# Router sums in four column quarters, and weighted sums that alternate array halves, in the context stage of a two-layer decoder

### What is the reference?

```python
def _L1_xattn_ref(q, k, v, Wq, bq, Wk, bk, Wv, bv, Wo, bo):
    query = q @ Wq + bq
    key_p = k @ Wk + bk
    value = v @ Wv + bv
    scores = jnp.einsum('bqd,bkd->bqk', query / jnp.sqrt(jnp.float32(D)), key_p)
    attn = jax.nn.softmax(scores, axis=-1)
    out = jnp.einsum('bqk,bkd->bqd', attn, value)
    return out @ Wo + bo
...
x = _layernorm(x + _L1_xattn_ref(x, ctx_1024, ctx_1024, ...), axis=-1)
...
# at the head of _L1_ffn_ref: N = 8192 tokens, E = 8 experts, K = 2 picks, hidden width 512
logits = jax.nn.relu(x @ rw1 + rb1) @ rw2 + rb2
vals, ids = jax.lax.top_k(logits, K)
probs = jax.nn.softmax(vals, axis=-1)
m = jax.nn.one_hot(ids_f, E, dtype=jnp.int32)
pos = jnp.cumsum(m, axis=0) - 1
```

### What does the change do?

`sum_hidden` no longer adds its four products in PSUM. Each of them goes to 32 columns of the array of its own and so to 32 PSUM partitions of its own (8 of them carry sums, the weights of the other 24 are zero). ScalarE copies all 128 partitions instead of 8, with the bias in the first quarter alone, and `score`, which before turned the sums with an identity of 8 x 8, multiplies them with a 128 x 8 matrix of ones and zeros (`add`), which turns them and adds the quarters at once. In `heads` the order is now lane by lane, and within a lane lower and upper half take turns; each lane waits for `router.placed` ahead of its first product. The values in `project` are made in the same alternating order. The constants are laid out to match on the host.

```diff
@@ -41,6 +41,7 @@
 NBLK = 2 * B * S // P + E
 DEPTH_SCALE = 12 ** -0.5
 CAP = 512
+QC = P // HB
 STRIDE, J = 16, 64
 JD = S // STRIDE
 KR = S + H
@@ -809,6 +810,7 @@
         v = [[sb(f"v{q}{j}", [KR, BG, D] if strided else [P, BG // 2, D]) for j in range(2)] for q in range(2)]
         v_row = lambda c: S * (c // 2 % 2)
         v_col = lambda c: c // 4 * 2 + c % 2
+        HALVES = sorted(range(BG), key=v_col)
         high = [sb(f"high{j}", [P, TG, NH]) for j in range(2)]
         shifted = [sb(f"shifted{j}", [P, TG, K]) for j in range(2)]
         prob = [sb(f"prob{j}", [P, TG, K]) for j in range(2)]
@@ -945,7 +947,7 @@
                                   stop=True).then_inc(k_done, 1)
                     for j in range(2):
                         g = 2 * G + j
-                        for b in range(BG):
+                        for b in (range(BG) if strided else HALVES):
                             if strided:
                                 if b == BG // 2:
                                     pe.wait_ge(k_ready, g + 1)
@@ -1004,22 +1006,19 @@
                                               shareT[j][:, t, S * b:S * (b + 1)], start=True, stop=True, skip_group_check=True)
                             i.then_inc(weighted, 1)
                         return
-                    for e in (1, 0):
-                        for j in range(2):
-                            g = 2 * G + j
-                            pe.wait_ge(share_copied, g + 1)
-                            pe.wait_ge(v_ready, g + 1)
-                            if e == 0 and again(G):
-                                pe.wait_ge(router.placed, g - 1)
-                            for c in range(BG):
-                                t, b = divmod(c, 2)
-                                if t % 2 == e:
-                                    rows = slice(v_row(c), v_row(c) + S)
-                                    i = pe.matmul(bank(j, HEADS[e])[:, v_col(c) * S:(v_col(c) + 1) * S],
-                                                  v[q][j][rows, v_col(c), :], shareT[j][rows, t // 2, S * b:S * (b + 1)],
-                                                  start=True, stop=True, skip_group_check=True)
-                            if e == 0:
-                                i.then_inc(weighted, 1)
+                    for j in range(2):
+                        g = 2 * G + j
+                        pe.wait_ge(share_copied, g + 1)
+                        pe.wait_ge(v_ready, g + 1)
+                        if again(G):
+                            pe.wait_ge(router.placed, g - 1)
+                        for c in HALVES:
+                            t, b = divmod(c, 2)
+                            rows = slice(v_row(c), v_row(c) + S)
+                            i = pe.matmul(bank(j, HEADS[t % 2])[:, v_col(c) * S:(v_col(c) + 1) * S],
+                                          v[q][j][rows, v_col(c), :], shareT[j][rows, t // 2, S * b:S * (b + 1)],
+                                          start=True, stop=True, skip_group_check=True)
+                        i.then_inc(weighted, 1)
 
                 def output(G):
                     for j in range(2):
@@ -1331,9 +1330,10 @@
             self.kept = [sb(f"kept{j}", [P, 2, TG]) for j in range(2)]
             self.over = [sb(f"over{j}", [P, 2, TG]) for j in range(2)]
         if hidden:
-            self.w1, self.w2 = sb("w1", [P, HID]), sb("w2", [P, HB, E])
-            self.b1, self.b2 = sb("b1", [P, HB]), sb("b2", [E, 1])
-            self.sums = [sb(f"sums{j}", [E, GC]) for j in range(2)]
+            self.w1, self.w2 = sb("w1", [P, HID]), sb("w2", [P, HB, QC])
+            self.b1, self.b2 = sb("b1", [P, HB]), sb("b2", [P, 1])
+            self.add = sb("add", [P, E])
+            self.sums = [sb(f"sums{j}", [P, GC]) for j in range(2)]
             self.h = [sb(f"h{j}", [P, HB, GC]) for j in range(2)]
         else:
             self.w = sb("w", [P, E])
@@ -1351,7 +1351,8 @@
         dram = self.core.dram
         todo = [(self.expert[:, :], "expert"), (self.tri[:, :], "tri")]
         if self.hidden:
-            todo += [(self.w1[:, :], "g_w1"), (self.w2[:, :, :], "g_w2"), (self.b1[:, :], "g_b1"), (self.b2[:, :], "g_b2")]
+            todo += [(self.w1[:, :], "g_w1"), (self.w2[:, :, :], "g_w2"), (self.b1[:, :], "g_b1"), (self.b2[:, :], "g_b2"),
+                     (self.add[:, :], "g_add")]
         else:
             todo += [(self.w[:, :], "e_wr")]
         if self.tickets:
@@ -1385,7 +1386,8 @@
 
         pe.wait_ge(self.h_copied, HB * (g + 1))
         for k in range(HB):
-            i = pe.matmul(bank[0:E, :], self.w2[:, k, :], self.h[j][:, k, :], start=k == 0, stop=k == HB - 1)
+            i = pe.matmul(bank[QC * k:QC * (k + 1), :], self.w2[:, k, :], self.h[j][:, k, :], start=True, stop=True,
+                          skip_group_check=True)
         i.then_inc(self.sums_done, 1)
 
     def score(self, pe, g, j, bank):
@@ -1397,7 +1399,7 @@
         for t in range(TG):
             to = bank[:, t * E:(t + 1) * E]
             if self.hidden:
-                i = pe.matmul(to, self.sums[j][:, t * P:(t + 1) * P], self.core.ident[0:E, 0:E], start=True, stop=True,
+                i = pe.matmul(to, self.sums[j][:, t * P:(t + 1) * P], self.add[:, :], start=True, stop=True,
                               skip_group_check=True)
             else:
                 i = pe.matmul(to, self.rT[j][:, t * P:(t + 1) * P], self.w[:, :], start=True, stop=True,
@@ -1427,7 +1429,7 @@
 
     def sums_on_scalar(self, act, g, j, bank):
         act.wait_ge(self.sums_done, g + 1)
-        act.activation(self.sums[j][:, :], bank[0:E, :], ACT.Identity, bias=self.b2[:, :]).then_inc(self.summed, 1)
+        act.activation(self.sums[j][:, :], bank, ACT.Identity, bias=self.b2[:, :]).then_inc(self.summed, 1)
 
     def choose(self, dve, G, bank):
 
@@ -2689,8 +2691,9 @@
     twice = lambda v: np.stack([v[:P], np.concatenate([v[P:], v[P:]])], axis=1)
     out["r_bias"] = np.ascontiguousarray(np.stack([twice(v) for v in np.split(a["L1_attn_b_hg"], 2)], axis=2))
     out["r_h0"] = np.ascontiguousarray(twice(a["L1_attn_h0"]))
-    out["g_w1"], out["g_w2"] = a["L1_ffn_rw1"], blocks(a["L1_ffn_rw2"])
-    out["g_b1"], out["g_b2"] = blocks(a["L1_ffn_rb1"]), a["L1_ffn_rb2"][:, None]
+    out["g_w1"], out["g_w2"] = a["L1_ffn_rw1"], np.pad(blocks(a["L1_ffn_rw2"]), ((0, 0), (0, 0), (0, QC - E)))
+    out["g_b1"], out["g_b2"] = blocks(a["L1_ffn_rb1"]), np.pad(a["L1_ffn_rb2"], (0, P - E))[:, None]
+    out["g_add"] = (np.arange(P)[:, None] % QC == np.arange(E)[None]).astype(f32)
     out["g_ew1"], out["g_ew2"] = by_expert(a["L1_ffn_ew1"]), blocks(a["L1_ffn_ew2"].reshape(E * HID, D)).reshape(P, -1)
     out["g_eb1"], out["g_eb2"] = blocks(a["L1_ffn_eb1"].reshape(-1)), a["L1_ffn_eb2"].reshape(1, -1)
     out["expert"] = np.ascontiguousarray(np.broadcast_to(np.arange(E, dtype=f32)[None] - E, (P, E)))
```

### Where does the old version spend its time?

How to read it: one execution, slowest core, us unless ns; L and a number is a source line. 1 busy time by engine, 2 the same in 40 slices (tenths; PEclk the granted TensorE clock), 3 DMA queues, 4 the chain that set the end, 5 groups by cost and what they waited for, 6 DMA issues and landing times. The chain is left out here.

```text
span 2627.3 us, 47383 instructions
## 1 busy us (share of the span) xinstructions
PE 2038.1 (78%) x15352; PEld 1370.5 (52%) x15353; DVE 1276.7 (49%) x4279; ACT 1073.0 (41%) x1943; POOL 699.3 (27%) x828
## 2 busy tenths in 40 slices
PE   6999996999997978774199999992454599994750
PEld 3777664666665765553166666661222355542430
DVE  4666664666666864555322222222676433331128
ACT  3555553555552433332133333332556354352113
POOL 0000000000000112666211111115775125345542
PEclk9999998999998868776599999996677698896885
DMA  3111101111102103220111111111110222110225
GB/s 122 33 36 36 36 17 54 45 36 41 38 15 76 55 19 101 74 74 32 33 37 38 38 39 38 38 36 42 38 34 24 71 81 73 49 49 9 73 76 156
DMA packets 127678, 132.24 MB, mean 50 GB/s; under 512 B 59110, under 2 KB 87121, under 8 KB 127322
## 3 DMA queue, kind: packets, MB, share of 16 engines
q1 hardware_dynamic: 106588, 97.81, 12.4%
q0 software_dynamic: 18688, 28.97, 3.7%
q10 hardware_dynamic: 2304, 4.20, 0.4%
HBM read 61.57 MB, written 36.78 MB: 37 GB/s over the span
## 5 line engine op out<-in xcount | busy, mean ns | idle before, releaser
L2020 DVE COPY gated_y<-psum 128x128 f32<-128x128 f32 x136 | 39.7, 292 | 342.7 <-PE psum L1971 342.7
L2002 ACT ACTIVATE gated_hT<-psum 128x512 f32<-128x512 f32 x136 | 81.2, 597 | 291.5 <-PE psum L1961 291.5
L1931 POOL DMA_DIRECT2D first_out<-gated_y x136 | 73.2, 538 | 427.7 <-DVE gated_y L2020 422.0
L1535 POOL DMA_INDIRECT second_in<-second_ticket,second_index x128 | 124.9, 976 | 145.4 <-DVE second_index L1524 105.2
L1955 PE MATMUL psum<-first_e_wg,gated_xT 128*128 x272 | 149.6, 632 | 16.6 <-ACT gated_xT L1994 8.5
L1535 POOL DMA_INDIRECT first_in<-first_rows,first_index x128 | 129.1, 1009 | 95.1 <-DVE first_index L1524 55.6
L2054 POOL DMA_INDIRECT recurrence_gather_rows<-first_out,recurrence_gather_index x128 | 135.0, 1055 | 52.5 <-issue 46.7
L1971 PE MATMUL psum<-first_e_wd,gated_hT 128*128 x1088 | 144.9, 276 | 1.0 <-DVE gated_y L2020 0.6
L1956 PE MATMUL psum<-first_e_wu,gated_xT 128*128 x272 | 140.0, 596 | 0.0
L1971 PEld LDWEIGHTS psum<-first_e_wd,gated_hT 128*128 128x128 f32 x1088 | 132.1, 192 | 2.1 <-issue 1.6
L2168 PE MATMUL psum<-ident,recurrence_xs 128*128 128x128 f32 x64 | 17.8, 433 | 144.2 <-DVE recurrence_res L2266 73.8
(11 more groups left out here) (421 smaller groups left out, 5129.9 us busy)
## 6 DMA issues: line engine op xcount, KB each, us to landing
gated_xs<-first_in SPq DMA_DIRECT2D x136, 64.0 KB, 1.8
first_out<-gated_y POOLq DMA_DIRECT2D x136, 64.0 KB, 1.8
returned<-context_zeros SPq DMA_DIRECT2D x16, 512.0 KB, 5.8
last_rows<-returned SPq DMA_DIRECT2D x16, 512.0 KB, 4.4
strided_cT<-in_ctx_last SPq DMA_DIRECT2D x16, 320.0 KB, 3.3
rotary_xs<-in_x SPq DMA_DIRECT2D x16, 256.0 KB, 2.9
X<-in_x SPq DMA_DIRECT2D x1, 4096.0 KB, 15.1
rotary_kT<-rotary_k_flat SPq DMA_DIRECT2D x64, 64.0 KB, 1.9
```

Of the source, the lines that this page charges most:

```text
L1535: pool.indirect_dma_start(array, bass.IndirectOffsetOnAxis(ap=self.index[q][j][:, k, t:t + 1].bitcast(U32), axis=0), what, None, **bounds) ...
L1931: pool.dma_start(computed[bass.ds(b * P, P), :], y[u % 2][:, :]).then_inc(stored[u % 2], 16)
L2002: act.activation(hT[(u - 1) % 2][:, :, :].rearrange("p k q -> p (k q)"), turn_bank[(u - 1) % 2], ACT.Copy)\
```

### What were the times without the change?

| what | value |
|---|---|
| time, median of 3 runs | 2624.19 us (2623.98 to 2624.75) |
| profiled execution, its own time | 2628.95 us |
| span of its trace | 2627.3 us |
| TensorE busy over the span (matmul) | 2038.1 us, 78% |
| VectorE, ScalarE, GpSimd busy | 1276.7, 1073.0, 699.3 us |
| mean granted TensorE clock | 0.862 of full |
| context stage with its router, by the first and last score product | 2121.4 to 2401.4 us of the span |
| the same, in the 40 us from 2230 to 2270 us: TensorE, VectorE, ScalarE, GpSimd busy | 36.43, 14.83, 17.90, 17.50 us |

### Faster or slower?

New time over old: 0.9847, so faster.

The kernel with the change takes 2586.47 us (median; 2580.21 to 2590.28) against 2624.47 us for the kernel before in the same comparison. The ratio is 0.9847, with a 95% interval of 0.9829 to 0.9866: it is faster by 1.5%, about 40 us by the ratio. The profiled execution is the fastest of the four (2580.21 us, with a span of 2578.5 us), and the profiled one of before took 2628.95 us, more than its median, so the two traces lie 48.8 us apart where the medians lie 38 us apart.

The account below looks back on a forecast made before the run. The prediction took TensorE to bound the context stage, busy 36.4 of each 40 us. From 2624 us it took 38 off for the router sums and added 2 for the weighted sums: 2588 us, range 2572 to 2606.

Parts of the forecast that it names:

- main step: Router sums: column quarters overlap, the body loses 4.8 us, 38 us in all; 5.2 us a body if they overlap fully.
- the price of the new order of the weighted sums: Weighted sums: lane 0 starts 2.5 us later, alternation must win it back; 0.3 us a body lost, 2 us in all.
- the bound of the body: Context stage: TensorE, busy 36.4 of each 40 us, sets the body's length; what leaves its queue should shorten the body.
- the 38 us: Router sums in the context stage: the total saving taken, at 4.8 us a body.
- this small term: Weighted sums in their new order: counted against the change, 0.3 us a body, 2 us in all.
- The working behind it: Weighted sums: start at about 2248.4, about 2.2 us, end near 2250.7, at half clock near 2252.5, against 2251.4 before.
- Brings nothing: Values: their new order was to save no time.
- the fear: Weighted sums: the longer idle time may lengthen the spell at 0.50 clock; no separate size given.

### Why was the prediction right?

The prediction said 2588 us with 2572 to 2606 us; measured were 2586.47 us. Its main step held. Of the smaller ones, the price of the new order of the weighted sums agrees with a number in the traces that stands there without the new order too, and the first of the stage's eight bodies (a body is one pass over two groups of tokens) gave far more than its share, in part because its clock was higher. That the forecast came within 2 us is therefore in part luck.

**The main cause.** Router sums: four products of 128 x 512 hidden values with narrow weights ran one after another into the same eight PSUM partitions. With each in its own 32 columns of the array they overlap, and the two lanes' sums take 1.88 us of TensorE's time instead of 6.96 us. With this part alone the kernel took 2588.99 us, 0.9862 of before; with all else of the change kept but the four products in one quarter of the columns the sums took 6.99 us and the kernel 2625.49 us, 0.9996 of before. So the overlap is shown as the cause, not only argued.

**The sums went from queue time to body time nearly one for one.** The prediction took TensorE as the bound of the body because it was busy 36.4 of 40 us and the others half of it or less. Held: the sums alone shortened a body by 4.90 us where they saved 5.08 us.

**How far the quarters overlap.** The trace of before showed only two column halves side by side, and the prediction went on from there to four, with 4.8 us a body. Measured were 5.08 us of TensorE's queue, 41 us for eight bodies where 38 us had been taken; in the kernel's time this part alone gave 36 us (32 to 41), so the 38 us fit. The Trainium skill, "TensorEngine Tiling (Array Packing)", section Theoretical Speedup, puts a small dimension of at most 32 at up to four times; this case shows 3.7 times, 6.96 to 1.88 us.

**The weighted sums.** The prediction said that lane 0 would start 2.5 us later, because in the new order it must wait until VectorE has placed the picks, and that the faster alternation would about pay for that: 0.3 us a body lost, 2 us in all. The wait held: TensorE waits 2.58 us in most bodies. The 0.3 us did not, though the traces seem to show it: from the first count of the picks to the output a steady body takes 6.44 us against 6.10 us before, 0.34 us more. But with the router sums alone changed and the old order of the weighted sums it takes 6.39 us, with the new order alone 6.00 us, and with the new order and the four products in one quarter 6.36 us. So the 0.34 us does not come from the order; it is no more than what single traces differ by. Over whole bodies the kernel with both parts is 0.23 us a body slower in its trace than the one with the sums alone (245.57 us for seven against 243.95), and their whole times are not told apart (0.9847 and 0.9862 of before, the intervals overlap). With the new order alone the kernel took 2623.82 us, 0.9985 of before, so 4 us faster (1 to 7), where the prediction had 2 us slower: this small term had the wrong sign. The working behind it has a slip: 2.2 us doubled from 2248.4 end at 2252.8 and not at 2252.5. Measured were 3.61 us at half clock, which would end at 2252.0.

**The first body.** The prediction priced all eight bodies alike. The first has no picks to wait for, and its weighted sums fell from 5.00 to 2.06 us. Of these 2.94 us some 2.0 are the alternation, by an estimate from the 2.00 us that 16 instructions take in the old order at full clock; the rest is that half clock (1.2 GHz) lay under a part of them before and not after. In all the first body became 11.0 us shorter, 5.1 of them in the sums; its mean granted clock was 0.83 before and 0.93 after. Why it was higher is open: with the new order alone it was 0.85, with the sums alone 0.80, and with the new order and the four products in one quarter 0.94.

**The values.** "Brings nothing" held: 1.80 us for the 32 instructions before and after.

**The clock.** The prediction feared that the longer idle time would lengthen the spell at half clock. The mean granted clock over the seven later bodies did fall, from 0.87 to 0.83. By the clock's records that is 10.7 us at half clock in a body of 39.7 us before, and 11.7 us in one of 35.1 us after. The kernel with the sums alone, which kept the short wait of 0.66 us, has 0.83 and 11.7 us as well. The two kernels with the longer wait and sums of 7 us have 0.87 and 10.2 us, and 0.86 and 11.2 us. So the fear is not borne out: the lower clock came with the shorter body and not with the longer wait.

**What was left on the table.** Alternation itself doubles the rate of the weighted sums: 32 instructions took 2.00 us at full clock, where 16 took that in the old order. In the change the wait hid it. With the lower half written to a free bank, so that only the output waits for the placed picks, the kernel took 2556.72 us, 0.9733 of before, 30 us better than the change. In the old order one instruction started every 112 ns; in the new one, at full clock too, two start within 7 ns of each other and the next two 112 ns later, as two halves side by side would. The Trainium skill, "TensorE: Matmul & The Clock Gate", section The mechanism, says that a weight load overlaps running products only where the row group differs. The trace agrees in that the two halves run side by side, but not in the "only": the output's products, with weights of 128 x 128 and 128 moving columns, also start 112 ns apart at full clock, and by the 430 ns of 512 columns their moving columns alone take about 107 ns of that (an estimate), so the next weights load under a running product in the same rows. Here the measurement decides.

### What carries over to other kernels?

Where TensorE bounds a stage and several products with few output columns add up in the same PSUM rows, give each its own column group and let the next product do the adding: here that turned 7 us into 1.9 us with no further instruction. When such an overlap is bought by a new order, ask of each product what it has to wait for in its new place: here a bank that VectorE was still reading held the products up by 2.6 us and hid what the overlap brings, and another bank was free. Price the first body apart from those behind it, since it has other waits and another clock. And before a small difference between two traces is put down to an edit, look at it in a run without that edit: the 0.34 us of the weighted sums were there, but for 0.05 us, without the new order too.

### What did the runs show of the hardware?

- Durations of single products do not show overlap. The router sums stand with 592 ns each before and after; only the starts tell the overlap: 430 ns from one to the next before, and after it four within about 20 ns and the next four 430 ns later.
- Four column quarters with all 128 rows and float32 data of 512 columns each ran 3.7 times as fast as one after another, with four different streams of moving data.
- Adding up in the same PSUM cells did not slow the products: 435 ns an instruction for the router sums before, 430 ns for projections with as many moving columns that add to no other product.
- Halves of the rows in turn run side by side, weight loads included: weights of 64 x 128 with 64 moving columns went from one instruction every 112 ns to two every 112 ns at full clock, and at 1.2 GHz from one to two every 213 ns (3.61 us for 32).
- Taking a wait of 2.6 us away from TensorE gave 3.9 us a body and not 2.6 us: 3.35 us of it is the earlier start of the output, as the weighted sums then ran at full clock in 2.00 us instead of 3.61 us at half clock and lay under VectorE's work. The mean granted clock rose from 0.83 to 0.88.
